# Small columns loaded by head, filling matmuls, and GpSimd's addition over the third key operand behind the first attention's parts

## The chip, the cores and the metric

One Trainium2 chip, one program on its 8 cores, each with its own data. The metric is the device time in microseconds (us) of the slowest core; each kernel is timed several times and the median is compared.

## The reference

A residual stream `x` of 4 x 256 tokens of 128 channels passes four blocks, each behind a layer normalisation without weights. 16 heads of 8 channels throughout:

```
x = x + xattn0(norm(x), ctx, mask0)   # 512 keys; q and k normalised per head (weights qn_*, kn_*), one mask row per batch
x = x + ffn0(norm(x))                 # self-attention over 256 tokens, norm, 8 experts (128 -> 256 -> 128, relu, top 2), norm
x = x + xattn1(norm(x), ctx, ctx, mask1)   # 512 keys, a mask for each query and key
x = x + ffn1(norm(x))                 # 8 experts (128 -> 512 -> 128, gelu, top 1)
```

Every attention is softmax(q k^T + mask) v followed by an output projection with bias. All arithmetic is in float32.

## The kernel before

A core owns 128 queries of one batch. It computes the first cross-attention (attention 0) for all 256 tokens of its batch, because the self-attention (attention 1) needs them as keys; the rest (experts 0, attention 2, experts 1) it does for its own 128. Each engine has its list of instructions written out by hand, in program order, and semaphores between them; PSUM is one tile `PS` of 8 banks of 512 float32.

**The head of the program.** SyncE issues the loads in the order of `load(...)` calls: `fold`, `x`, `keys`, `first` and so on; a pack is one tensor of several weights side by side (`PACKS`). TensorE folds the head-wise centring into the weights (`fold`), projects keys and queries (`project_centred`), and gets the variance of each head by a product with `gmat` (`head_variances`). The rows of `gmat`, `lnw` and of the four bias columns `bk2`, `bk1`, `bq1`, `bq2` are in the order "channel, head"; the kernel works in the order "head, channel". So TensorE multiplies them with a reordered identity (`small_columns`, `bias_column`), and VectorE and ScalarE copy the results out of PSUM bank 3 (`small`, `bias_columns`).

**Parts.** Scores are made in bfloat16 with each operand split in three parts (high, middle, low). For attention 0 ScalarE makes the high parts of keys and queries and the middle part of the keys (`high_part_normed`, `middle_part`), VectorE the remainders, the queries' middle part and both low parts (`rest_normed`, the cast at L864, `low_part` at L707). `parts_ready[0]` (keys) and `parts_ready[1]` (queries) are then signalled, and TensorE lays the parts out as operands (`build`, L998 and L1002; eight pieces of keys, four of queries, moved to SBUF by ScalarE at L525 and VectorE at L723).

**GpSimd** meanwhile fills blanks and selections, multiplies the values by the mask (L437), zeroes the whole key operand of attention 2, `Kop[2]` (L439, 128 x 4096 bfloat16), and adds a column to all of it in place (L442). Behind these in its list stand one reordered weight, the parts of attention 2's keys (L448 to L454), the masks of attention 2 (L456, L457) and the normalisations (L394). When the parts of attention 2's keys are ready, SyncE stores them, reads them back into `Kop[2]` with 12 transfers, and then issues the loads of the second experts.

**Attention.** TensorE takes turns: "max" turns (L1049) make scores whose row maxima VectorE reduces (L736, L738), "rows" turns (L1039) transpose the maxima, which VectorE adds into the query operand (L749). After the first turns the score steps (L1074), ScalarE's exponentials (L539), and the value products (L1099) are interleaved with the other turns:

```
for n in range(steps):
    for turn in range(made, TURNS_MADE[i][n]):
        turn_step(i, turn)
    score_step(i, n)
```

Attention 0 has 24 turns (16 max, 8 rows), attention 1 has 8. `keep_warm(n, bank)` issues n products of zeros (128 x 128 by 128 x 512, bfloat16) into a bank that is free; seven of them stand ahead of attention 0 (`WARM_HEADS`).

Of the kernel before, what the change touches and what calls it, by code (L numbers as in the profile page):

```python
# [9 lines left out]
ACT = mybir.ActivationFunctionType  # L10
# [3 lines left out]
P = 128  # L14
B, SQ, SK, D = 4, 256, 512, 128
OWN = B * SQ // CORES
H, DH = 16, 8
HU = 4
UNITS = H // HU
E = 8  # L20
# [30 lines left out]
    ("first", (("gmat", H), ("lnw", 4), ("wv0", D))),  # L51
    ("first_rows", (("bv0", D), ("bv2", D))),
    ("middle", (("wk2", D), ("bk2", 1), ("wv2", D), ("wo0", D), ("wk1", D), ("bk1", 1), ("wq1", D), ("bq1", 1), ("wv1", D),
# [3 lines left out]
    ("last", (("wq2", D), ("bq2", 1), ("wo2", D), ("affcol", 2), ("gateW0", E), ("gateW1", E))),  # L57
# [87 lines left out]
def build(nc, I, out):  # L145
    ctx = ExitStack()
    with ctx:
# [66 lines left out]
        pack, packs = {}, {}  # L214
        for group, names in PACKS:
            tile = sb(f"pack_{group}", [P, sum(w for _, w in names)])
            packs[group] = tile
# [7 lines left out]
        heads_first, cmat_first = sb("heads_first", [P, P]), sb("cmat_first", [P, D])  # L225
        weights_first = {f"w{n}": sb(f"w{n}_first", [P, D]) for n in ("k2", "k1", "q1", "q2")}
        small = sb("small", [P, H + 4])
        gmat, lnw = small[:, 0:H], small[:, H:H + 4]
        BIASES_OF = ("bk2", "bk1", "bq1", "bq2")
        bias_columns = sb("bias_columns", [P, len(BIASES_OF)])  # L230
        bias = {n: bias_columns[:, c:c + 1] for c, n in enumerate(BIASES_OF)}
# [23 lines left out]
        small_ps, small_ready, biases_ps, biases_ready = sem("small_ps"), sem("small_ready"), sem("biases_ps"), sem("biases_ready")  # L255
        orders_ready, weights_ready = sem("orders_ready"), sem("weights_ready")
# [87 lines left out]
        TOKENS_EARLY, WARM_VALUES = 2, 1  # L344
        VALUE_BANK = (6, 6, 6, 3)
# [4 lines left out]
        @block.sync  # L350
        def _(sp):
            def load(group):
                src = I[group].partition_broadcast(P) if group.endswith("rows") else I[group]
                sp.dma_start(pack[group][:], src).then_inc(loaded[group], 16)
# [8 lines left out]
            load("keys")  # L363
            load("first")
# [24 lines left out]
        def _(pool):  # L389
# [48 lines left out]

            G.memset(Kop[2][:].bitcast(F32), 0.0).then_inc(k2_blank, 1)  # L439
# [22 lines left out]
        def _(act):  # L462
# [45 lines left out]
            def high_part(i, kq):  # L508
                a = A[i]
                act.wait_ge(a.proj_ps[kq], 1)  # L510
                w = (a.keys, a.nq)[kq]
                S.activation(parts[i][kq][:, 0, :], PS[:, kq, 0:w], ACT.Identity,
                             bias=bias[f"b{'kq'[kq]}{i}"]).then_inc(a.hi_ready[kq], 1)
# [83 lines left out]
            act.wait_ge(small_ready, 1)  # L597
# [3 lines left out]
            act.wait_ge(biases_ps, 1)  # L601
            S.copy(bias_columns[:, 0:3], PS[:, 3, 32:35]).then_inc(biases_ready, 1)
            act.wait_ge(A[2].proj_ps[0], 1)
            act.wait_ge(biases_ready, 1)
            S.activation(kfull2[:], PS[:, 6, :], ACT.Identity, bias=bias["bk2"]).then_inc(k2_full, 1)
# [3 lines left out]
            act.wait_ge(biases_ps, 2)  # L609
            S.copy(bias_columns[:, 3:4], PS[:, 3, 35:36]).then_inc(biases_ready, 1)  # L610
# [21 lines left out]
        def _(dve):  # L632
# [62 lines left out]
            def rest_part(i, kq):  # L695

                a = A[i]
                dve.wait_ge(a.hi_ready[kq], 1)
                w = (a.keys, a.nq)[kq]
                V.scalar_tensor_tensor(rest[kq][:, 0:w], PS[:, kq, 0:w], bias[f"b{'kq'[kq]}{i}"], parts[i][kq][:, 0, :],  # L700
                                       ALU.add, ALU.subtract).then_inc(a.rest_ready[kq], 1)
# [140 lines left out]
            V.tensor_copy(cmat_first[:].rearrange("p (h d) -> p h d", d=DH), by_head(cmat)).then_inc(orders_ready, 1)  # L842
            V.tensor_copy(heads_first[:].rearrange("p (h d) -> p h d", d=DH), by_head(ident)).then_inc(orders_ready, 1)
# [6 lines left out]
            dve.wait_ge(small_ps, 1)  # L850
            V.tensor_copy(small[:], PS[:, 3, 0:H + 4]).then_inc(small_ready, 1)
            over_deviation(0)
            dve.wait_ge(small_ready, 1)
# [20 lines left out]
            dve.wait_ge(biases_ready, 1)  # L874
# [23 lines left out]
            dve.wait_ge(biases_ready, 2)  # L898
# [13 lines left out]
        def _(pe):  # L912
# [29 lines left out]

            def small_columns():

                mm(PS[:, 3, 0:H + 4], heads_first[:], packs["first"][:, 0:H + 4], start=True, stop=True).then_inc(small_ps, 1)

            def bias_column(names):

                for n in names:
                    at = 32 + BIASES_OF.index(n)  # L950
                    last = mm(PS[:, 3, at:at + 1], heads_first[:], pack[n], start=True, stop=True)
                last.then_inc(biases_ps, 1)
# [68 lines left out]
            def turn_step(i, n):  # L1021
# [4 lines left out]
                if n >= 2:  # L1026
                    pe.wait_ge(a.turn_done, n - 1)
                else:
                    for j in range(2):
                        bank_left(i, at + j)  # L1030
                    if n == 1:

                        pe.wait_ge(a.v_ready, a.nk)
                        pe.wait_ge(biases_ready, 2)
# [78 lines left out]
            def start_cross0():  # L1113
                build(0, 0, 2)
                build(0, 2, 4)
                turn_step(0, 0)
                turn_step(0, 1)
                build(0, 4, 6)
                build(0, 6, 8)
                turn_step(0, 2)  # L1120
                turn_step(0, 3)
                build(0, 8, 10)
                turn_step(0, 4)
                build(0, 10, 12)
                turn_step(0, 5)
                turn_step(0, 6)

            def start_self():
                build(1, 0, 2)
                build(1, 2, 4)  # L1130
                turn_step(1, 0)
# [21 lines left out]
            def attention(i):  # L1153
# [4 lines left out]
                for n in range(steps):  # L1158
                    for turn in range(made, TURNS_MADE[i][n]):
                        turn_step(i, turn)  # L1160
# [73 lines left out]
            pe.wait_ge(orders_ready, 1)  # L1234
# [5 lines left out]
            pe.wait_ge(loaded["first"], 16)  # L1240
            pe.wait_ge(orders_ready, 2)
            pe.wait_ge(folded_ready[1], 1)
            small_columns()
            pe.wait_ge(small_ready, 1)
            head_variances(0, SK)
            pe.wait_ge(turned, 1)
            project_centred(1, xT, SQ)
            value_products(0, ctxT, 2)
# [3 lines left out]
            bias_column(("bk2", "bk1", "bq1"))  # L1252
# [3 lines left out]
            pe.wait_ge(loaded["last"], 16)  # L1256
            pe.wait_ge(biases_ready, 1)
            bias_column(("bq2",))
# [113 lines left out]
```

## Time and profile before

| | before |
|---|---|
| time, median of 3 runs | 156.06 us (155.1 to 156.78) |
| the profiled execution's own time | 156.82 us |
| span of its slowest core (core 0) | 155.0 us |
| spans of the 8 cores | 148.6 to 155.0 us |
| busy: TensorE / VectorE / ScalarE / GpSimd | 83% / 54% / 48% / 24% of the span |
| TensorE's mean granted clock, core 0 | 0.879 of full speed |

The spans and the rows come from one profiled execution. Engines: PE is TensorE's matmuls, PEld its weight loads, DVE is VectorE, ACT is ScalarE, POOL is GpSimd, SP is SyncE. L707 is line 707 of the kernel. A granted clock of 1.00 is 2.4 GHz, of 0.50 is 1.2 GHz.

### The profile page before, as it was taken

To read this page: it belongs to the slowest core of one execution; us is meant where nothing else is said; L and a number is where in the kernel's file an instruction comes from. 1 tells how busy PE (TensorE), PEld (TensorE's weight loads), DVE (VectorE), ACT (ScalarE), POOL (GpSimd) and SP (SyncE) were. 2 spreads that over 40 slices of the span, in tenths; PEclk is the share of its full clock that TensorE was granted. 3 is DMA by queue.
4 is the path that set the end of the run, shared out by engine and by line. 5 is a ranking of instruction groups with operands and counts; after the bars stand their busy time and mean duration, and the time that the engine had idled before them with its cause. 6 is when DMAs were issued, how large, how long until landed. Compare 5 with 4: busy or idle time off the path is not lost.

```text
span 155.0 us, 2995 instructions; the slowest of 8 cores (148.6 to 155.0 us)
## 1 busy us (share of the span) xinstructions
PE 128.4 (83%) x1150; PEld 74.7 (48%) x1150; DVE 83.9 (54%) x215; ACT 75.0 (48%) x180; POOL 36.8 (24%) x67
## 2 busy tenths in 40 slices
PE   7799960577969887997887998998677899999993
PEld 2579720132323332443544544993332445469993
DVE  2303489946596898224476435855388941442132
ACT  4433470056676788710555830740415656139750
POOL 8984999996000000001000001002000000010000
PEclk9999995555555899999965599999999999999999
DMA  4789920003599981000000000000000000000000
GB/s 134 134 217 269 271 89 0 0 2 138 102 151 280 388 293 51 4 0 0 0 4 0 4 0 0 0 4 0 0 2 0 4 0 4 0 0 6 0 0 17
DMA packets 7182, 9.95 MB, mean 64 GB/s; under 512 B 504, under 2 KB 4480, under 8 KB 7168
## 3 DMA queue, kind: packets, MB, share of 16 engines
q1 hardware_dynamic: 7168, 9.76, 23.6%
q8 instruction: 9, 0.15, 0.4%
q14 instruction: 5, 0.04, 0.1%
HBM read 9.30 MB, written 0.46 MB: 63 GB/s over the span
## 4 chain that ended last, share of the span: by engine, by line
PE 49%; issue 20%; DVE 18%; ACT 6%; DMA 3%; POOL 2%; SPq 1%; POOLq 0%; DVEq 0%; ACTq 0%
PE PS L1206 7%; PE PS L998 7%; PE PS L1215 6%; DVE kparts L707 6%; PE PS L1099 5%; PE PS L1049 5%; DVE mst L736 5%; PE PS L1074 4%; DMA pack_keys<-in_keys 3%; ACT prob L539 2%; PE PS L956 2%; PE PS L935 2%; PE PS L923 2%; PE PS L961 2%; ACT Qop L525 2%
## 5 line engine op out<-in xcount | busy, mean ns | idle before, releaser
L539 ACT ACTIVATE prob<-PS 128x512 f32<-128x512 f32 x56 | 30.6, 595 | 16.0 <-PE PS L1074 15.5
L935 PE MATMUL PS<-warm 128*128 128x512 bf16 x93 | 26.1, 407 | 1.2 <-POOL warm L412 0.9
L394 POOL TENSOR_TENSOR rs<-veps,minus_half 128x1 f32<-128x1 f32 (+1 forms) x5 | 2.9, 578 | 95.6 <-DVE veps L662 95.6
L736 DVE TENSOR_REDUCE mst<-PS 128x2 bf16<-128x1024 f32 x16 | 19.1, 1227 | 7.2 <-PE PS L1049 7.2
L1049 PE MATMUL PS<-Kop,Qop 64*128 64x512 bf16 (+1 forms) x64 | 13.0, 454 | 5.9 <-ACT Qop L525 1.5
L1099 PE MATMUL PS<-prob,Vop 128*9 128x128 f32 (+1 forms) x320 | 16.8, 342 | 0.1
L1074 PE MATMUL PS<-Qop,Kop 64*128 64x128 bf16 (+1 forms) x160 | 13.2, 277 | 1.8 <-ACT prob L539 1.7
L935 PEld LDWEIGHTS PS<-warm 128*128 128x128 bf16 x93 | 9.9, 109 | 9.9 <-issue 2.8
L525 ACT ACTIVATE Kop<-PS,special_k 128x512 bf16<-128x512 f32 x11 | 7.0, 685 | 14.5 <-PE PS L1002 12.1
L577 ACT ACTIVATE hid<-PS,w1s 128x128 f32<-128x128 f32 x48 | 12.9, 376 | 0.5 <-PE PS L1206 0.4
L998 PE MATMUL PS<-kparts,select_k 32*128 32x512 bf16 (+1 forms) x48 | 6.6, 472 | 7.8 <-DVE kparts L707 7.7
L1215 PE MATMUL PS<-w2s,hid 128*128 128x128 f32 x96 | 12.6, 277 | 0.0
L1206 PE MATMUL PS<-xT,w1s 128*128 128x128 f32 x96 | 12.5, 277 | 0.0
L1215 PEld LDWEIGHTS PS<-w2s,hid 128*128 128x128 f32 x96 | 11.5, 192 | 0.3
L1206 PEld LDWEIGHTS PS<-xT,w1s 128*128 128x128 f32 x96 | 11.5, 192 | 0.0
L732 DVE CUSTOM_DVE_ANT_0 junk<-PS,mask_qk 128x512 bf16<-128x512 f32 x16 | 10.2, 686 | 1.1 <-PE PS L1049 1.0
L442 POOL TENSOR_SCALAR Kop<-Kop,special_k 128x4096 bf16<-128x4096 bf16 x1 | 10.6, 10628 | 0.1
L1074 PEld LDWEIGHTS PS<-Qop,Kop 64*128 64x128 bf16 x160 | 6.0, 105 | 9.4 <-issue 7.2
L1099 PEld LDWEIGHTS PS<-prob,Vop 128*9 128x9 f32 x320 | 7.4, 94 | 5.8 <-issue 2.2
L1049 PEld LDWEIGHTS PS<-Kop,Qop 64*128 64x128 bf16 x64 | 3.4, 104 | 12.5 <-DVE mst L736 5.5
L826 DVE SCALAR_TENSOR_TENSOR XB<-PS,gweight,XB 128x128 f32<-128x128 f32 x14 | 4.9, 351 | 8.2 <-PE PS L1215 7.7
L707 DVE TENSOR_TENSOR kparts<-rest_k,kparts 128x512 bf16<-128x512 f32 (+1 forms) x2 | 8.9, 4439 | 0.5 <-ACT kparts L518 0.5
(183 smaller groups left out, 173.2 us busy)
## 6 DMA issues: line engine op xcount, KB each, us to landing
w1s<-in_w SPq DMA_DIRECT2D x1, 2064.0 KB, 13.1
w2s<-in_w SPq DMA_DIRECT2D x1, 2048.0 KB, 18.5
w1s<-in_w SPq DMA_DIRECT2D x1, 1032.0 KB, 10.1
w2s<-in_w SPq DMA_DIRECT2D x1, 1024.0 KB, 13.0
Kop<-kept_k SPq DMA_DIRECT2D x12, 64.0 KB
pack_middle_rows<-in_middle_rows SPq DMA_DIRECT2D x1, 520.0 KB, 9.1
pack_middle<-in_middle SPq DMA_DIRECT2D x1, 449.5 KB, 7.7
kept_k<-kparts SPq DMA_DIRECT2D x1, 384.0 KB, 2.6
```

Of the source, the lines that this page charges most:

```text
L442: G.tensor_scalar(Kop[2][:], Kop[2][:], special[0][:], None, ALU.add).then_inc(k2_blank, 1)
L539: S.activation(prob[:, u % 2, (2 * k + s % 2) * BANK:(2 * k + s % 2 + 1) * BANK], PS[:, score_place(s), :], ACT.Exp, scale=a.exp_scale).th ...
L577: S.activation(hid[:, e % HIDDEN, f, :], PS[:, e % 4, f * P:(f + 1) * P], m.act, bias=w1s[i][:, e, m.ft * P + f:m.ft * P + f + 1]).then_in ...
L707: V.tensor_tensor(parts[i][kq][:, 2, :], rest[kq][:, 0:w], parts[i][kq][:, 1, :], ALU.subtract).then_inc(a.parts_ready[kq], 1)
L736: V.tensor_reduce(mst[:, g, b, ROW_MAX:P:HALF], PS[:, at:at + 2, :], AX.X, ALU.max).then_inc(a.turn_done, 1)
L935: mm(PS[:, bank, :], repeated(P), repeated(BANK), start=True, stop=True)
L998: last = mm(piece_bank(i, n)[:, c, :], select[kq][rows, s, pair, :], parts[i][kq][rows, s, :], start=s == 0, stop=s == PARTS - 1 and not m ...
L1049: last = mm(PS[:, at + j, c * a.keys:(c + 1) * a.keys], Qop[i][head_rows(j), pair, q * P:(q + 1) * P], Kop[i][head_rows(j), pair, :], star ...
L1074: last = mm(PS[:, banks[j], c * a.nq:(c + 1) * a.nq], Kop[i][head_rows(j), pair, (kt + k) * P:(kt + k + 1) * P], Qop[i][head_rows(j), pair ...
L1099: last = mm(PS[32 * h:32 * h + VW, VALUE_BANK[u], 0:a.nq], Vop[i][:, kt, u * HU + h, :], prob[:, u % 2, at:at + a.nq], start=kt == 0, stop ...
L1206: last = mm(PS[:, e % 4, f * P:(f + 1) * P], w1s[i][:, e, f * P:(f + 1) * P], xT[:, 0:P], start=True, stop=True)
L1215: last = mm(PS[:, 4 + e % DOWNS, 0:D], hid[:, e % HIDDEN, f, :], w2s[i][:, e, f * D:(f + 1) * D], start=f == 0, stop=f == m.ft - 1)
```

## The change

1. A new pack `by_head` holds `gmat`, `lnw` and the four bias columns (24 float32 a row, 96 bytes); it is loaded between `keys` and `first`, with its rows taken in the order of heads. `small_columns`, `bias_column`, the reordered identity, the copies out of PSUM and their waits go.
2. GpSimd waits for `A[0].parts_ready[1]` before it zeroes `Kop[2]` and adds to it.
3. Products of zeros are added: three into bank 3 ahead of attention 0's first turn, two into bank 0 ahead of its third, two into bank 6 ahead of its second score step; two into bank 3 ahead of attention 1's first turn, three into bank 6 ahead of its second score step.

```
-    ("first", (("gmat", H), ("lnw", 4), ("wv0", D))),
+    ("by_head", (("gmat", H), ("lnw", 4), ("bk2", 1), ("bk1", 1), ("bq1", 1), ("bq2", 1))),
+    ("first", (("wv0", D),)),
...
+        FILLED = {(0, 1): 2, (1, 1): 3}
...
+                if group == "by_head":
+                    src = src.rearrange("(d h) c -> h d c", h=H)
...
             load("keys")
+            load("by_head")
             load("first")
...
+            pool.wait_ge(A[0].parts_ready[1], 1)
             G.memset(Kop[2][:].bitcast(F32), 0.0).then_inc(k2_blank, 1)
...
-            act.wait_ge(biases_ps, 1)
-            S.copy(bias_columns[:, 0:3], PS[:, 3, 32:35]).then_inc(biases_ready, 1)
             act.wait_ge(A[2].proj_ps[0], 1)
-            act.wait_ge(biases_ready, 1)
...
-            V.tensor_copy(heads_first[:].rearrange("p (h d) -> p h d", d=DH), by_head(ident)).then_inc(orders_ready, 1)
...
-            dve.wait_ge(small_ps, 1)
-            V.tensor_copy(small[:], PS[:, 3, 0:H + 4]).then_inc(small_ready, 1)
             over_deviation(0)
-            dve.wait_ge(small_ready, 1)
+            dve.wait_ge(loaded["by_head"], 16)
...
             def start_cross0():
                 build(0, 0, 2)
                 build(0, 2, 4)
+                keep_warm(3, 3)
                 turn_step(0, 0)
                 turn_step(0, 1)
                 build(0, 4, 6)
                 build(0, 6, 8)
+                pe.wait_ge(A[0].turn_done, 1)
+                keep_warm(2, 0)
                 turn_step(0, 2)
...
             def start_self():
                 build(1, 0, 2)
                 build(1, 2, 4)
+                keep_warm(2, 3)
                 turn_step(1, 0)
...
                 for n in range(steps):
+                    if (i, n) in FILLED:
+                        bank_left(i, 6)
+                        keep_warm(FILLED[i, n], 6)
                     for turn in range(made, TURNS_MADE[i][n]):
...
-            pe.wait_ge(loaded["first"], 16)
-            pe.wait_ge(orders_ready, 2)
-            pe.wait_ge(folded_ready[1], 1)
-            small_columns()
-            pe.wait_ge(small_ready, 1)
+            pe.wait_ge(loaded["by_head"], 16)
             head_variances(0, SK)
             pe.wait_ge(turned, 1)
             project_centred(1, xT, SQ)
+            pe.wait_ge(loaded["first"], 16)
             value_products(0, ctxT, 2)
...
-            bias_column(("bk2", "bk1", "bq1"))
 
             project(2, 0, ctxT, SK, 6)
             turn_deviations(1, SQ)
-            pe.wait_ge(loaded["last"], 16)
-            pe.wait_ge(biases_ready, 1)
-            bias_column(("bq2",))
             keep_warm(WARM_HEADS)
```

## Rows read from the trace of the kernel before

**Rows 1.** The page, span in 40 slices: TensorE's granted clock, busy DMA.

```profile
PEclk9999995555555899999965599999999999999999
DMA  4789920003599981000000000000000000000000
```

**Rows 2.** The chain that ended last: start, duration, what.

```profile
9.84 1.89 PE PS L961 x8
...
15.99 1.26 PE PS L951 x6
...
19.89 0.52 ACT kparts L518
20.43 8.46 DVE kparts L707
...
29.03 1.46 PE PS L998 x6
```

**Rows 3.** Timeline, core 0: start, duration, engine, line, operation.

```profile
17.54 1.80 POOL L439 MEMSET Kop<- 128x2048 f32 x1
19.44 10.63 POOL L442 TENSOR_SCALAR Kop<-Kop,special_k 128x4096 bf16<-128x4096 bf16 x1
...
19.63 0.48 DVE L684 SCALAR_TENSOR_TENSOR centred_q<-centred_q,small,PS 128x256 f32<-128x256 f32 x1 [1.49 <-PE PS L968]
...
29.31 0.90 DVE L864 CAST qparts<-rest_q 128x256 bf16<-128x256 f32 x1
```

**Rows 4.** Timeline, core 2: the same instructions there.

```profile
15.92 0.69 DVE L707 TENSOR_TENSOR kparts<-rest_k,kparts 128x512 bf16<-128x512 f32 x1 [0.32 <-ACT kparts L518]
...
19.05 9.09 DVE L707 TENSOR_TENSOR qparts<-rest_q,qparts 128x256 bf16<-128x256 f32 x1
28.07 0.74 DVE L723 TENSOR_SCALAR Kop<-PS,special_k 128x512 bf16<-128x512 f32 x1
...
18.97 10.63 POOL L442 TENSOR_SCALAR Kop<-Kop,special_k 128x4096 bf16<-128x4096 bf16 x1
```

**Rows 5.** DMA issues: KB each, us to landing.

```profile
mask_raw<-in_mask_row SPq DMA_DIRECT2D x1, 64.0 KB, 4.2
keepraw<-in_mask_col SPq DMA_DIRECT2D x1, 0.5 KB, 5.6
```

**Rows 6.** Timeline, SyncE: issue of the load in 4-byte pieces.

```profile
3.09 0.43 SPq L366 DMA_DIRECT2D keepraw<-in_mask_col  x1
```

**Rows 7.** Timeline, core 0: TensorE ahead of attention 0.

```profile
18.96 0.64 PE L968 MATMUL PS<-pack_fold,squared_q 128*128 128x128 f32 x2
...
19.67 2.06 PE L935 MATMUL PS<-warm 128*128 128x512 bf16 x7
```

**Rows 8.** Timeline, core 0: first turn of attention 0; idle before it in brackets.

```profile
33.12 1.04 PE L1049 MATMUL PS<-Kop,Qop 64*128 64x512 bf16 x4 [0.86 <-ACT Qop L525]
```

**Rows 9.** Timeline, core 0, VectorE: first maxima, then the second, fourth and last rows.

```profile
33.77 2.36 DVE L736 TENSOR_REDUCE mst<-PS 128x2 bf16<-128x1024 f32 x2 [2.00 <-PE PS L1049]
...
43.03 0.41 DVE L749 TENSOR_TENSOR Qop<-PS,Qop 128x256 bf16<-128x256 f32 x1
...
50.41 0.42 DVE L749 TENSOR_TENSOR Qop<-PS,Qop 128x256 bf16<-128x256 f32 x1 [0.62 <-PE PS L1039]
...
61.53 0.42 DVE L749 TENSOR_TENSOR Qop<-PS,Qop 128x256 bf16<-128x256 f32 x1 [0.49 <-PE PS L1039]
```

**Rows 10.** Timeline, core 0, VectorE: output projections of attentions 0 and 1.

```profile
69.46 0.42 DVE L783 TENSOR_TENSOR X<-PS,XB 128x256 f32<-128x256 f32 x1 [1.72 <-PE PS L1183]
...
92.71 0.29 DVE L783 TENSOR_TENSOR XB<-PS,XB 128x128 f32<-128x128 f32 x1 [1.28 <-PE PS L1183]
```

**Rows 11.** Timeline, core 2, VectorE: the same two.

```profile
66.83 0.42 DVE L783 TENSOR_TENSOR X<-PS,XB 128x256 f32<-128x256 f32 x1 [1.72 <-PE PS L1183]
...
87.88 0.29 DVE L783 TENSOR_TENSOR XB<-PS,XB 128x128 f32<-128x128 f32 x1 [1.28 <-PE PS L1183]
```

**Rows 12.** Windows of core 2 through attention 1: busy times, granted clock.

```profile
80.00:82.00 2.00, 1.57 (x38) 0.88 (x38) 1.74 (x4) 1.27 (x4) 0.00 (x0) 1.00 0.00 0
```

More of the change, by code:

```diff
@@ L50 @@
     ("keys", (("ctxT", SK),)),
-    ("first", (("gmat", H), ("lnw", 4), ("wv0", D))),
+    ("by_head", (("gmat", H), ("lnw", 4), ("bk2", 1), ("bk1", 1), ("bq1", 1), ("bq2", 1))),
+    ("first", (("wv0", D),)),
     ("first_rows", (("bv0", D), ("bv2", D))),
-    ("middle", (("wk2", D), ("bk2", 1), ("wv2", D), ("wo0", D), ("wk1", D), ("bk1", 1), ("wq1", D), ("bq1", 1), ("wv1", D),
+    ("middle", (("wk2", D), ("wv2", D), ("wo0", D), ("wk1", D), ("wq1", D), ("wv1", D),
                 ("wo1", D))),
@@ L56 @@
                      ("affine3", D), ("gateB0", E), ("gateB1", E))),
-    ("last", (("wq2", D), ("bq2", 1), ("wo2", D), ("affcol", 2), ("gateW0", E), ("gateW1", E))),
+    ("last", (("wq2", D), ("wo2", D), ("affcol", 2), ("gateW0", E), ("gateW1", E))),
 )
@@ L212, in build @@
         wT = sb("wT", [E, P])
-        pack, packs = {}, {}
+        pack = {}
         for group, names in PACKS:
             tile = sb(f"pack_{group}", [P, sum(w for _, w in names)])
-            packs[group] = tile
             pack[group] = tile
@@ L224, in build @@
         ctxT, ident, cmat = pack["ctxT"], pack["ident"], pack["cmat"]
-        heads_first, cmat_first = sb("heads_first", [P, P]), sb("cmat_first", [P, D])
+        cmat_first = sb("cmat_first", [P, D])
         weights_first = {f"w{n}": sb(f"w{n}_first", [P, D]) for n in ("k2", "k1", "q1", "q2")}
[L227 to L231, printed above, removed]
+        gmat, lnw = pack["gmat"], pack["lnw"]
         b2s = sb("b2s", [E, 2, D])
@@ L353, in load @@
                 src = I[group].partition_broadcast(P) if group.endswith("rows") else I[group]
+                if group == "by_head":
+                    src = src.rearrange("(d h) c -> h d c", h=H)
                 sp.dma_start(pack[group][:], src).then_inc(loaded[group], 16)
@@ L363, in _ @@
             load("keys")
+            load("by_head")
             load("first")
@@ L512, in high_part @@
                 S.activation(parts[i][kq][:, 0, :], PS[:, kq, 0:w], ACT.Identity,
-                             bias=bias[f"b{'kq'[kq]}{i}"]).then_inc(a.hi_ready[kq], 1)
+                             bias=pack[f"b{'kq'[kq]}{i}"]).then_inc(a.hi_ready[kq], 1)
             def middle_part(i, kq):
@@ L596, in _ @@
             centre(1, SQ)
-            act.wait_ge(small_ready, 1)
+            act.wait_ge(loaded["by_head"], 16)
             high_part_normed(0)
             repeat_deviations(1, SQ // P)
-            act.wait_ge(biases_ps, 1)
-            S.copy(bias_columns[:, 0:3], PS[:, 3, 32:35]).then_inc(biases_ready, 1)
             act.wait_ge(A[2].proj_ps[0], 1)
-            act.wait_ge(biases_ready, 1)
-            S.activation(kfull2[:], PS[:, 6, :], ACT.Identity, bias=bias["bk2"]).then_inc(k2_full, 1)
+            S.activation(kfull2[:], PS[:, 6, :], ACT.Identity, bias=pack["bk2"]).then_inc(k2_full, 1)
             middle_part(0, 0)
             high_part_normed(1)
-            act.wait_ge(biases_ps, 2)
-            S.copy(bias_columns[:, 3:4], PS[:, 3, 35:36]).then_inc(biases_ready, 1)
             S.activation(unused[:], eps[:, 0:1], ACT.Exp)
@@ L699, in rest_part @@
                 w = (a.keys, a.nq)[kq]
-                V.scalar_tensor_tensor(rest[kq][:, 0:w], PS[:, kq, 0:w], bias[f"b{'kq'[kq]}{i}"], parts[i][kq][:, 0, :],
+                V.scalar_tensor_tensor(rest[kq][:, 0:w], PS[:, kq, 0:w], pack[f"b{'kq'[kq]}{i}"], parts[i][kq][:, 0, :],
                                        ALU.add, ALU.subtract).then_inc(a.rest_ready[kq], 1)
@@ L941, in fold @@
                 mm(PS[:, 2 + kq, D:D + 1], cmat_first[:], pack[b], start=True, stop=True).then_inc(fold_ps[kq], 1)
[L943 to L952, printed above, removed]
             def project_centred(kq, src, w):
@@ L1119, in start_cross0 @@
                 build(0, 6, 8)
+                pe.wait_ge(A[0].turn_done, 1)
+                keep_warm(2, 0)
                 turn_step(0, 2)
@@ L1239, in _ @@
             turn(N[0])
[L1240 to L1244, printed above, removed]
+            pe.wait_ge(loaded["by_head"], 16)
             head_variances(0, SK)
@@ L1247, in _ @@
             project_centred(1, xT, SQ)
+            pe.wait_ge(loaded["first"], 16)
             value_products(0, ctxT, 2)
```

26 lines of the change are left out of this document (11 added, 15 removed).

## Prediction

> **What bounds the kernel now.** I began with the span in slices, then the chain of waits, then the timelines of VectorE and GpSimd around the chain's longest piece. In slices of 155.0/40 = 3.875 us, the granted clock of TensorE is 0.5 from slice 7 to slice 13, that is from 23.3 to 50.4 us, and 0.5 to 0.6 again from 77.5 to 89.1 us; elsewhere it is full or nearly so [rows 1]. So two stretches run at 1.2 GHz: the first half of attention 0, and attention 1.
>
> The longest piece of the chain is one VectorE instruction, the keys' low part (L707), with 8.46 us from 20.43; the first `build` follows at 29.03 [rows 2]. The same instruction on core 2 takes 0.69 us, as it ran there before GpSimd's addition; on that core the queries' low part, half as large, begins 0.08 us after the addition and takes 9.09 us [rows 4]. The addition takes 10.63 us on both cores [rows 3, 4]. So it is not the subtraction that is slow: VectorE stands still while GpSimd adds over `Kop[2]`. Not every VectorE instruction does. The multiplication that reads one operand from PSUM took 0.48 us inside the addition [rows 3], and the move of an operand piece out of PSUM 0.74 us in its last part [rows 4]. The queries' cast, SBUF to SBUF, took 0.90 us for 256 columns at the addition's end [rows 3]. While VectorE stood still TensorE ran out of work, and its clock fell.
>
> By the Trainium skill (SBUF — State Buffer, Who interferes with whom) a VectorE instruction with two SBUF inputs contends with a GpSimd instruction that reads SBUF, and one with a single SBUF input outside the two-port modes doesn't. By that rule, too, the addition is harmless beside the turns of attention 0, and rows 3 and 4 agree with it.
>
> **Small columns by head.** Products of bias columns (L951) stand on the chain with 1.26 us; TensorE's projection of attention 2's keys comes behind them in its list, then the queries' deviations; ScalarE's middle part of the keys, and so VectorE's low part, come behind that projection in ScalarE's list [rows 2]. All of them move up 1.26 us. The earlier product and copy (L945, L851) lie mostly beside other work, and I count nothing for them.
>
> The new load is the unknown. Its 128 rows of 96 bytes must be in SBUF by 9.84 us, when the variances begin [rows 2]. It is issued where `first` was, ahead of the mask row; the nearest rows are the mask row, 4.2 us from issue to landing, and the 128 pieces of 4 bytes issued right behind it at 3.09 us, 5.6 us [rows 5, 6]. So small pieces cost 1.4 us and one issue (0.43), some 1.9 us in the queue. Issued near 2.1 us with a time to landing between 4.2 and 5.6 us and up to 1.9 more, the load is there between 6.3 and 9.6 us, just ahead of its use. I take no delay; the bounds are 0 and +1 us, which also hold what the loads behind it, up to 1.9 us later, may hold up.
>
> By the Trainium skill (DMA: Bandwidth & Descriptors, Specifications) transfers under 512 bytes are read, modified and written back, which speaks against rows of 96 bytes. Rows 5 and 6 agree that small pieces land late; by that rule the bound of +1 us would be the value, and the sum 1 us higher.
>
> **The addition behind the parts.** Without the hold the keys' low part starts at 19.89 + 0.52 + 0.02 - 1.26 = 19.2 us and takes 0.69 [rows 2, 4], so the keys' parts are ready at 19.9. What is late next is not VectorE but TensorE's own list: the queries' turned deviations end at 18.96 + 0.64 - 1.26 = 18.3, and the seven warming products behind them take 2.06 us [rows 7]; `build` begins at 20.4 us instead of 29.03. That is **-8.6 us**. The queries' parts follow on ScalarE and VectorE: remainder, cast and low part. I take 0.48 us for the first and the last, the row of an instruction over 256 columns, and 0.3 (an estimate, a third of its row) to 0.90 for the cast [rows 3]: ready at 21.2 to 21.8 us. The first `build`, 1.46 us at half clock [rows 2], covers most of that.
>
> GpSimd then waits until about 21.5, zeroes for 1.80 and adds for 10.63 us [rows 3], until 34. Queued behind its wait are a weight, attention 2's key parts, two masks, and through these SyncE's transfers and the loads of the second experts: all some 4 us later than now (21.5 - 17.54). The DMA engines, empty by slice 17 (66 us) [rows 1], are then empty by 70 us; attention 2 and the second experts end the program, in its last 45 us. I cost that at nothing; without that cover it would be 4 us. Beside the addition VectorE now has maxima (from PSUM), rows (one operand from PSUM, one from SBUF) and one move from PSUM. By rows 3 and 4 such instructions aren't held: 0; the upper bound, all 10.63 us, is a rival below.
>
> **Fills and the clock, attention 0.** I mark progress by VectorE's rows turns. From the second (43.03) to the fourth (50.41) at half clock: 7.38 us, 3.69 per group. From the fourth to the eighth (61.53) at full clock: 11.12 us, 2.78 per group [rows 9]. If the clock holds, the two slow groups give 2 x (3.69 - 2.78) = 1.8 us. The opening, from the first `build` (29.03) to the second rows turn, takes 14.0 us [rows 2, 9]. Full clock can shorten it to no less than two groups (5.6) and some 3 us (an estimate; 33.77 - 29.03 = 4.7 now, part of it ScalarE's) that builds and moves take before the first maxima, so 8.6; it need not shorten at all, since ScalarE's moves don't change. I take 11.2, near the middle, because both kinds of wait occur there: the first turn waits 0.86 us for ScalarE [rows 8], the first maxima 2.00 for TensorE [rows 9]. Gain 2.8, bounds 0 to 5.4.
>
> The seven fills cost 2.06/7 = 0.29 us each at full clock [rows 7], twice that at half (an estimate from the ratio of the clocks). Three fall where TensorE waits 0.86 us for ScalarE [rows 8]; without that wait they cost 0.9. The other four, 1.2 us, are within the opening's bounds. Sum for attention 0: **-4.6 us**, bounds +1 to -7.2.
>
> **Attention 1.** From output projection to output projection core 0 takes 92.71 - 69.46 = 23.25 us, core 2 87.88 - 66.83 = 21.05 [rows 10, 11]. Core 2 had its full clock [rows 12] where core 0 lost it [rows 1]. So the clock is worth 2.2 us. Five fills cost 1.5 us at full clock, 2.9 at half, less what lies in waits. Whether they hold the clock no row shows. I take half: **-1.1 us**, bounds +1.5 to -2.2.
>
> **The sum.** 155.0 - 8.6 - 4.6 - 1.1 = 140.7 us of span. The profiled execution lies 1.82 us above its span, which gives 142.5, and 0.76 above the median, which gives 141.7: I say 142.
>
> **The rivals.**
>
> *The fills don't hold the clock.* Speaking for it: from 29 to 50 us TensorE was at work again and the clock stayed at 0.5 [rows 1]. Against it: here the clock is full when the builds begin, where before it had fallen in 7 us without work. If it falls soon after on the slowest core, the opening gains 1 us, the two slow groups nothing, attention 1 nothing, and the fills cost perhaps 1: 156.06 - 8.6 - 1 + 1 = 147.5. That would be the change not doing what it says.
>
> *The clock falls on one of eight cores for a while.* The slowest core sets the time, and of cores 0 and 2, which run the same list, one lost its clock in attention 1 and one didn't [rows 1, 12]. Half of the 5.7 us of clock gains is lost: 144.5.
>
> *All goes at its earliest.* Opening 8.6 and both clocks held: 155.0 - 8.6 - 7.2 - 2.2 = 137.0 of span, 138 at the median.
>
> *The hold moves with the addition (slower).* If maxima and rows are held after all, VectorE stands still from 23.3 to 34 us, and its first maxima come at the 33.8 of before [rows 9]: nothing is won, the clock falls again, and 12 fills at half clock cost 12 x 0.59 = 7.1, less some 4 in waits: 159 us. It decides from a hold of about 10 us; half of one would leave about 150. Against it speak the 0.48 and 0.74 us [rows 3, 4].
>
> **How the numbers follow.** Forecast 0.45 (140.5 to 143.5), part of the clock lost 0.24, fills in vain 0.2, all earliest 0.06, the hold moves 0.03, something unforeseen 0.02. The range from 139 to 147.8 leaves out the last two, most of the earliest case and the tail of the fills in vain, some 0.15. A measurement of this kernel can tell about 1% from no change. Faster by more: 0.95; within: 0.02; slower: 0.03.
>
> **What would show it.** L707 for the keys near 0.7 us on all cores, no L951, `build` at 20 to 21 us behind the warming products; GpSimd's addition at about 23 us with VectorE's maxima and rows unstretched beside it; a granted clock of 1.00 from 23 to 35 us and through attention 1; the second rows turn near 31.6 us and the last near 48. The prediction is wrong if the variances wait for the small load, if a VectorE instruction in attention 0 stretches beside the addition, or if the clock falls between 23 and 35 us on most cores.

## The result, and the profile after

The changed kernel takes 139.52 us (median of 4, 138.76 to 141.75), beside 156.01 us for the kernel before in the same rounds: a ratio of 0.893 [0.885, 0.901]. The forecast was 142.0, its range 139.0 to 147.8. Medians are over all runs, while the ratios and their intervals leave out runs in a slower state of the chip (here the one of 141.75 us). The profiled execution took 138.76 us, with a span of 137.0 us on core 3, the slowest; that of before had 155.0 us, on core 0.

Slices of 137.0/40 = 3.425 us, granted clock and busy DMA, the lines that answer to [rows 1]:

```profile
PEclk9975799997799999999999999999999999999999
DMA  4678984000223999940000000000000000000000
```

The long stretch at half clock is gone, and attention 1 has full clock throughout. Short ones are left in the head (slices 2 to 4; more on it in the last section) and in attention 0 (slices 9 and 10). The transfers end as early as before: from slice 18 (counted from 0) the DMA line is empty, at 61.7 us; in [rows 1] from slice 16, at 62.0.

Timeline of core 3, VectorE (start, duration, operation, idle time before it), answering to [rows 3, 4, 9]:

```profile
17.46 0.69 DVE L702 TENSOR_TENSOR kparts<-rest_k,kparts 128x512 bf16<-128x512 f32 x1 [0.29 <-ACT kparts L518]
...
18.58 0.29 DVE L856 CAST qparts<-rest_q 128x256 bf16<-128x256 f32 x1
18.91 0.42 DVE L702 TENSOR_TENSOR qparts<-rest_q,qparts 128x256 bf16<-128x256 f32 x1
...
21.51 3.67 DVE L731 TENSOR_REDUCE mst<-PS 128x2 bf16<-128x1024 f32 x3 [1.31 <-PE PS L1027]
25.10 0.41 DVE L744 TENSOR_TENSOR Qop<-PS,Qop 128x256 bf16<-128x256 f32 x1
...
27.98 0.42 DVE L744 TENSOR_TENSOR Qop<-PS,Qop 128x256 bf16<-128x256 f32 x1
...
34.58 0.42 DVE L744 TENSOR_TENSOR Qop<-PS,Qop 128x256 bf16<-128x256 f32 x1 [0.52 <-PE PS L1017]
...
45.71 0.42 DVE L744 TENSOR_TENSOR Qop<-PS,Qop 128x256 bf16<-128x256 f32 x1 [0.49 <-PE PS L1017]
46.05 0.41 DVE L862 TENSOR_TENSOR XB<-X,pack_middle_rows 128x256 f32<-128x256 f32 x1
...
53.64 0.42 DVE L778 TENSOR_TENSOR X<-PS,XB 128x256 f32<-128x256 f32 x1 [1.72 <-PE PS L1168]
...
74.66 0.29 DVE L778 TENSOR_TENSOR XB<-PS,XB 128x128 f32<-128x128 f32 x1 [1.27 <-PE PS L1168]
```

GpSimd beside it, core 3:

```profile
19.39 1.80 POOL L439 MEMSET Kop<- 128x2048 f32 x1 [2.11 <-DVE qparts L702]
21.29 10.63 POOL L442 TENSOR_SCALAR Kop<-Kop,special_k 128x4096 bf16<-128x4096 bf16 x1
```

And TensorE ahead of attention 0, core 3, answering to [rows 2, 7]:

```profile
16.04 0.44 PE L947 MATMUL PS<-pack_fold,squared_q 128*128 128x128 f32 x2
16.32 1.69 PE L925 MATMUL PS<-warm 128*128 128x512 bf16 x7
18.30 0.82 PE L977 MATMUL PS<-kparts,select_k 32*128 32x512 bf16 x6 [0.29 <-DVE kparts L702]
```

The reader should see three things. The keys' low part takes 0.69 us where it took 8.46, because the addition no longer runs beside it. The addition still takes 10.63 us, from 21.29 to 31.92, and the maxima and rows inside that time have the lengths they have outside it (1.2 us for one maximum, 0.41 or 0.42 for rows). And the marks of the prediction can be set against each other, core 0 before against core 3 after:

| us | before | after | change | forecast |
|---|---|---|---|---|
| first `build` begins | 29.03 | 18.30 | -10.73 | -8.6 |
| opening, to the second rows turn | 14.00 | 9.68 | -4.32 | -2.8 |
| second to fourth rows turn | 7.38 | 6.60 | -0.78 | -1.8 |
| fourth rows turn to first output projection | 19.05 | 19.06 | +0.01 | 0 |
| attention 1, projection to projection | 23.25 | 21.02 | -2.23 | -1.1 |
| from there to the end | 62.29 | 62.34 | +0.05 | 0 |
| span | 155.0 | 137.0 | -18.0 | -14.3 |

The medians differ by 16.5 us, not 18.0: the profiled execution of after is at the fast end of its kernel, that of before 0.8 us above its median.

Where the time came from is seen better from the mean over all eight cores, since the core that ends last changes from execution to execution. The same marks, read from the timelines of each core, averaged, for the main experiments too (described below):

| mean of 8 cores, us | second rows turn at | opening | second to fourth rows | attention 1 | span |
|---|---|---|---|---|---|
| before | 40.91 | (split by the hold) | 7.28 | 22.51 | 152.1 |
| before, columns alone | 41.26 | (split by the hold) | 7.34 | 21.99 | 151.9 |
| before, fills alone | 39.78 | (split by the hold) | 6.18 | 21.05 | 148.2 |
| before, addition alone | 30.85 | 10.30 | 7.04 | 21.59 | 140.7 |
| after without fills | 28.16 | 10.42 | 7.20 | 21.78 | 138.2 |
| after | 27.26 | 9.71 | 6.21 | 21.02 | 135.6 |

(On six cores of before, cores 2 to 7, the first `build` comes early, at 15.8 to 18.9 us, and the next one waits for the queries' parts, which are held there in place of the keys' low part. So a mean opening says nothing for the kernels with the addition in its old place.)

### The profile page after: what moved, and what is told of

Its sections match the earlier page's. It is cut to its first block, busy times and chain, and to the rows that moved or that the text cites. A ratio compares the mean times of both kernels' runs of the same rounds, so it can differ in the third digit from the quotient of the medians.

```text
span 137.0 us, 2991 instructions; the slowest of 8 cores (133.6 to 137.0 us)
## 1 busy us (share of the span) xinstructions
PE 118.9 (87%) x1152; PEld 68.8 (50%) x1152; DVE 75.2 (55%) x213; ACT 74.8 (55%) x178; POOL 36.7 (27%) x67
## 4 chain that ended last, share of the span: by engine, by line
PE 44%; issue 23%; DVE 17%; ACT 8%; DMA 3%; POOL 2%; SPq 1%; POOLq 0%; DVEq 0%; ACTq 0%
PE PS L1191 8%; PE PS L1200 7%; DVE mst L731 6%; PE PS L1077 5%; PE PS L925 4%; PE PS L1027 4%; DMA pack_keys<-in_keys 3%; PE PS L977 3%; ACT prob L539 3%; PE PS L1052 3%; DVE mst L733 2%; PE PS L940 2%; POOL rs L393 2%; PE PS L935 2%; DVE XB L821 1%
## 5 line engine op out<-in xcount | busy, mean ns | idle before, releaser
L925 PE MATMUL PS<-warm 128*128 128x512 bf16 x105 | 29.0, 398 | 1.6 <-POOL warm L411 0.9
L925 PEld LDWEIGHTS PS<-warm 128*128 128x128 bf16 x105 | 10.5, 105 | 11.6 <-issue 2.5
L1077 PE MATMUL PS<-prob,Vop 128*9 128x128 f32 (+1 forms) x320 | 16.0, 328 | 0.2 <-ACT prob L539 0.2
L1052 PE MATMUL PS<-Qop,Kop 64*128 64x128 bf16 (+1 forms) x160 | 11.3, 243 | 2.1 <-ACT prob L539 2.0
L1027 PE MATMUL PS<-Kop,Qop 64*128 64x512 bf16 (+1 forms) x64 | 10.7, 371 | 2.4 <-DVE mst L731 1.3
L1052 PEld LDWEIGHTS PS<-Qop,Kop 64*128 64x128 bf16 x160 | 5.2, 95 | 8.7 <-issue 7.2
L752 DVE RECIPROCAL rden<-PS 128x4 f32<-128x4 f32 (+1 forms) x12 | 2.2, 187 | 11.7 <-PE PS L1087 11.7
L467 ACT COPY xT<-PS 128x256 f32<-128x256 f32 (+1 forms) x4 | 1.3, 316 | 13.2 <-PE PS L908 13.2
L744 DVE TENSOR_TENSOR Qop<-PS,Qop 128x256 bf16<-128x256 f32 x16 | 6.7, 420 | 2.7 <-PE PS L1017 2.5
```

The source lines that it names most:

```text
L925: mm(PS[:, bank, :], repeated(P), repeated(BANK), start=True, stop=True)
L1027: last = mm(PS[:, at + j, c * a.keys:(c + 1) * a.keys], Qop[i][head_rows(j), pair, q * P:(q + 1) * P], Kop[i][head_rows(j), pair, :], star ...
L1052: last = mm(PS[:, banks[j], c * a.nq:(c + 1) * a.nq], Kop[i][head_rows(j), pair, (kt + k) * P:(kt + k + 1) * P], Qop[i][head_rows(j), pair ...
L1077: last = mm(PS[32 * h:32 * h + VW, VALUE_BANK[u], 0:a.nq], Vop[i][:, kt, u * HU + h, :], prob[:, u % 2, at:at + a.nq], start=kt == 0, stop ...
```

## The experiments

Ratios are to the kernel before, run in the same rounds on the same chip; its medians there were 156.52, 156.77 and 156.55 us.

**The addition alone.** The kernel before with one line more:

```
+            pool.wait_ge(A[0].parts_ready[1], 1)
             G.memset(Kop[2][:].bitcast(F32), 0.0).then_inc(k2_blank, 1)
```

> The kernel before with the addition alone moved: GpSimd waits for the queries' parts of attention 0; small columns and fills as before. Theory (the hold is lifted, and the fills are needed for the clock): L707 for the keys 0.7 us on every core, first build near 21 us instead of up to 29, but the clock falls in attention 0's opening and in attention 1 on most cores; 145 to 148 us. Rival (TensorE keeps its clock by itself once it no longer runs dry): opening near 9.8 us as in the changed kernel, attention 1 still 23 us on some cores; 142 to 143 us.

Measured: 145.07 us, ratio 0.928 [0.924, 0.932]. The time is the theory's, the way there only partly: the opening is as short as 9.45 to 10.5 us on seven cores without any fill, and attention 1 takes 21.0 to 21.7 us on all cores, though the clock falls there on seven (granted 0.57 to 0.80 in some window of 4 us). In attention 0 the clock falls later than the theory had it. Windows of core 0 (busy time of PE, PEld, DVE, ACT, POOL, then the granted clock, DMA share, GB/s):

```profile
26.00:30.00 4.00, 3.05 (x34) 1.17 (x28) 3.75 (x5) 3.23 (x6) 4.00 (x1) 0.93 0.02 4
30.00:34.00 4.00, 3.21 (x28) 1.27 (x24) 2.92 (x4) 2.84 (x6) 4.00 (x1) 0.50 0.00 0
```

**The columns alone.** The kernel before with part 1 of the change, no wait, no fills.

> The changed kernel without its wait on GpSimd and without its fills, that is the kernel before with the small columns loaded by head. Theory: the addition holds VectorE as before and begins when GpSimd's own list gets there, so the columns' 1.3 us disappear in the hold: 155 to 156.5 us. Rival (the columns count by themselves): first build and everything behind it 1.3 to 2 us earlier, 154 us or less.

Measured: 155.99 us, ratio 0.997 [0.994, 1.000], not told from no change. What the columns win ahead of the addition is lost in the hold, which moves to another instruction. VectorE of core 0:

```profile
18.88 10.61 DVE L855 CAST qparts<-rest_q 128x256 bf16<-128x256 f32 x1
```

The keys' low part runs ahead of the hold (from 17.76, 0.69 us), and the queries' cast, 0.29 us without it, takes 10.61. It has one SBUF input; the Trainium skill (SBUF — State Buffer, Who interferes with whom) names casts among the instructions that can run in a mode that takes both ports, and this one's hold agrees.

**The fills alone.** The kernel before with the twelve products of part 3 (the first three behind a wait for the bias columns, which lie in the same bank).

```
+                pe.wait_ge(biases_ready, 2)
+                keep_warm(3, 3)
                 turn_step(0, 0)
```

> The kernel before with the twelve fills alone (the three in bank 3 behind the wait for the last bias column). Theory: in attention 0 the clock has already fallen when the first fill comes, so the seven there win nothing and cost up to 1 us at half clock; the five in attention 1 hold the clock and bring its 23 us to 21: 154 to 155.5 us. Rival (fills also bring a fallen clock back): attention 0's opening and slow groups shorten by several us: 150 to 152 us.

Measured: 152.38 us, ratio 0.973 [0.969, 0.977]; between the two. Attention 1 takes 21.04 to 21.06 us on all cores, which both had. But the groups of attention 0 shorten too, from 7.28 to 6.18 us in the mean: with fills a clock that has already fallen comes back. Windows of core 3:

```profile
28.00:32.00 4.00, 3.01 (x20) 1.22 (x20) 3.38 (x5) 0.69 (x1) 3.91 (x4) 0.50 0.00 0
32.00:36.00 4.00, 4.00 (x27) 0.92 (x23) 1.81 (x2) 1.26 (x2) 3.68 (x5) 0.50 0.22 85
36.00:40.00 4.00, 3.70 (x32) 1.25 (x30) 2.49 (x4) 3.47 (x6) 1.47 (x1) 0.79 0.22 61
...
44.00:48.00 4.00, 2.62 (x38) 1.11 (x36) 3.72 (x5) 3.79 (x8) 0.00 (x0) 0.94 0.81 206
```

From 28 to 36 us it is 0.50, as in [rows 1]; from 36 on it is higher, where in [rows 1] it stays at 0.5 until 50 us. That the seven fills of attention 0 win nothing once the clock is low, as the theory had it, is wrong.

**The change without its fills.**

```
-                keep_warm(3, 3)
...
-                keep_warm(2, 0)
...
-                keep_warm(2, 3)
...
-        FILLED = {(0, 1): 2, (1, 1): 3}
+        FILLED = {}
```

> The changed kernel without its twelve fills. Theory (the fills hold the clock in both attentions): opening 12 to 14 us instead of 9.7, the next two groups 7.4 instead of 5.9, attention 1 up to 23 us on some cores: 144 to 147 us. Rival (only attention 1 needs them): opening 9.7, attention 1 23: 141 to 142 us. Rival (none is needed): 139 to 140 us.

Measured: 142.66 us, ratio 0.917 [0.909, 0.924], below the theory's 144 to 147: the opening is long on two cores only, and attention 1 takes 23 us on one. With it the change splits, in the order in which the parts were added: addition -11.4 us (156.5 to 145.1), columns on top -2.4 (to 142.7), fills -3.1 (to 139.5). By the ratios it is -11.3, -1.7 and -3.7, so the last two are known to about 1 us. In the table of means the fills' share lies in the groups (-0.99), attention 1 (-0.76) and the opening (-0.71). Core 2 of this kernel, the windows in which it loses its clock in both attentions:

```profile
22.00:26.00 4.00, 3.78 (x38) 1.47 (x36) 3.66 (x4) 3.71 (x8) 4.00 (x1) 0.79 0.05 15
26.00:30.00 4.00, 2.59 (x22) 1.39 (x24) 3.37 (x5) 3.23 (x6) 4.00 (x2) 0.50 0.00 0
30.00:34.00 4.00, 4.00 (x36) 1.14 (x32) 2.71 (x3) 2.17 (x4) 3.77 (x6) 0.50 0.00 0
...
62.00:66.00 4.00, 3.66 (x43) 1.90 (x40) 2.54 (x4) 2.10 (x4) 0.00 (x0) 0.50 0.00 0
```

**An instruction with two SBUF inputs beside the moved addition.** The claim that the addition is harmless in its new place rests on which instructions VectorE has there. In the changed kernel `XB = X + bo0` runs behind attention 0's turns (L862, 0.41 us); here it is moved behind the first rows turn.

```
+                    if (i, n) == (0, 3):
+                        dve.wait_ge(loaded["middle_rows"], 16)
+                        count(V.tensor_tensor(XB[:], X[:], pack["bo0"].unsqueeze(1).to_broadcast([P, 2, D]), ALU.add))
...
-            dve.wait_ge(loaded["middle_rows"], 16)
-            link(V.tensor_tensor(XB[:], X[:], pack["bo0"].unsqueeze(1).to_broadcast([P, 2, D]), ALU.add))
+            sync()
```

> The changed kernel with VectorE's addition of the residual and the output bias (two SBUF inputs, 256 columns, 0.41 us) moved from behind attention 0's turns to just behind the first rows turn, that is beside GpSimd's addition. Theory (an instruction with two SBUF inputs stands still until the addition is nearly over, one with an operand from PSUM doesn't): it takes 4 to 6 us, the turns behind it come that much later, 143 to 146 us. Rival (the hold depends on which began first, or on the parts' tensors): 0.4 us, 139 to 141 us.

Measured: 146.73 us, ratio 0.940 [0.935, 0.945], 7 us slower than the changed kernel. VectorE of core 5, then GpSimd:

```profile
26.02 0.41 DVE L744 TENSOR_TENSOR Qop<-PS,Qop 128x256 bf16<-128x256 f32 x1
26.36 5.04 DVE L772 TENSOR_TENSOR XB<-X,pack_middle_rows 128x256 f32<-128x256 f32 x1
31.32 2.35 DVE L731 TENSOR_REDUCE mst<-PS 128x2 bf16<-128x1024 f32 x2
```

```profile
22.22 10.63 POOL L442 TENSOR_SCALAR Kop<-Kop,special_k 128x4096 bf16<-128x4096 bf16 x1
```

Rows turns of the same shape, with one input in PSUM, pass at 0.41 us, and the addition with both inputs in SBUF is held for 5.04. TensorE then runs out of work and its clock falls; the same core's windows:

```profile
28.00:32.00 4.00, 0.00 (x0) 0.00 (x0) 4.00 (x2) 0.65 (x2) 4.00 (x1) 0.82 0.00 0
32.00:36.00 4.00, 3.10 (x18) 0.86 (x18) 3.02 (x4) 1.69 (x4) 3.77 (x6) 0.50 0.00 0
```

So the hold costs 4.7 us of opening (14.41 in the mean of the cores instead of 9.71) and then 1.2 in the next two groups (7.45 instead of 6.21).

**An instruction with one SBUF input in that place**, a maximum over `X` whose result nobody uses.

```
+                    if (i, n) == (0, 3):
+                        count(V.tensor_reduce(unused2[:], X[:], AX.X, ALU.max))
```

> The changed kernel with a VectorE maximum over the residual stream (one SBUF input, 256 columns, its result unused) just behind the first rows turn, where the run with two SBUF inputs had its addition. Theory (one SBUF input isn't held): 0.3 to 0.4 us beside GpSimd's addition, 139 to 140.5 us. Rival (whatever reads SBUF alone is held): 4 to 6 us and 143 to 147 us.

Measured: 139.93 us, ratio 0.893 [0.887, 0.898]. VectorE of core 6, with GpSimd's addition running from 22.43 to 33.06:

```profile
26.56 0.41 DVE L772 TENSOR_REDUCE unused<-X 128x2 f32<-128x256 f32 x1
```

It isn't held. The two instructions differ in operation too; that the operation doesn't decide it, the rows turns show, which add as the held one does, with one operand in PSUM. The two runs agree with the Trainium skill (SBUF — State Buffer, Who interferes with whom): two SBUF inputs contend with a GpSimd instruction that reads SBUF; one, outside the two-port modes, doesn't.

**The changed kernel again**, as a measure beside the next two.

> The changed kernel as it is, to stand beside the others on one chip. Both theories: 139 to 141 us.

Measured: 139.35 us, ratio 0.892 [0.888, 0.895].

**Fills in the head of the program.** What sets the time now is mostly when the first `build` begins: 15.7 to 19.3 us by core, with nearly equal ways from there. On the five late cores the variances of the keys take 1.71 to 1.86 us, on the others 1.04. To see whether TensorE's clock is behind it, four products of zeros are added there.

```
+            keep_warm(3)   # ahead of the wait for the keys
...
+            keep_warm(1)   # behind the turned tokens
```

> The changed kernel with three more fills while TensorE waits for the keys and one while it waits for their squares. In the changed kernel the products of the head (variances, values, projections) take about twice as long on the cores that begin attention 0 late as on the others, though the granted clock reads 1.00 on all. Theory (these cores' TensorE still runs at 1.2 GHz in the head, and steady work releases it): first build near 16 us on all cores instead of 18 to 19 on five of them, 136.5 to 138.5 us. Rival (the late cores are late because their loads land late): first build unchanged, 139 to 141 us, up to 0.5 us more for the fills themselves.

Measured: 138.97 us, ratio 0.886 [0.882, 0.891]; not told apart from the changed kernel's. The head's products have full speed, and the slowest core waits elsewhere. TensorE of core 0:

```profile
8.46 1.04 PE L940 MATMUL PS<-pack_by_head,squared_k 128*128 128x16 f32 x8 [0.43 <-ACT squared_k L488]
...
9.87 1.05 PE L918 MATMUL PS<-pack_first,pack_keys 128*128 128x128 f32 x8
...
15.34 2.05 PE L913 MATMUL PS<-pack_keys,wk_first 128*128 128x512 f32 x2 [3.19 <-POOL wk_first L401]
```

It waits 3.19 us for the weight of attention 2's keys, which GpSimd reorders once `middle` has landed, 9.9 us after its issue.

**Those, and more fills in attention 0** (two ahead of the third and of the fourth score step).

```
-        FILLED = {(0, 1): 2, (1, 1): 3}
+        FILLED = {(0, 1): 2, (0, 2): 2, (0, 3): 2, (1, 1): 3}
```

> The same with two fills more ahead of each of attention 0's third and fourth score steps, where three cores of the changed kernel lost their clock for a while. Theory: the two groups between the second and the fourth rows turn take 5.9 us on all cores instead of 6.6 to 6.75 on three, up to 0.7 us less than with the early fills alone where such a core is the slowest. Rival (TensorE is the bound there): each pair costs up to 0.4 us, the same time or 0.5 us more.

Measured: 140.1 us, ratio 0.892 [0.887, 0.897]. The two groups take 5.93 us on all eight cores, and nothing is won: the first `build`, up to 20.7 us, sets the time.

**The weight earlier, with and without the early fills.** `wk2` moves from the pack `middle` to `first`, and GpSimd reorders it as soon as that has landed; the wait for the rest of `middle` moves behind the warming products.

```
-    ("first", (("wv0", D),)),
+    ("first", (("wv0", D), ("wk2", D))),
...
+            pool.wait_ge(loaded["first"], 16)
+            weights_by_head("wk2")
...
             keep_warm(WARM_HEADS)
+            pe.wait_ge(loaded["middle"], 16)
```

With the early fills:

> The kernel with early fills, and the key weight of attention 2 loaded with the small first pack instead of the middle pack. With the early fills TensorE's products of the head run at full speed on all cores, but on the two slowest it waits 3.2 us for GpSimd's copy of that weight, which waits for the middle pack. Theory: that wait goes, first build at 16 to 18 us on all cores, 136.5 to 138 us. Rival (something else in the head is as late): 138.5 to 139.5 us as with the early fills alone.

Without:

> The changed kernel with that weight loaded early and without the early fills. Theory (both limits bind, the clock in the head on some cores and the weight on others): first build still 18 to 19.3 us on several cores, 138.5 to 139.5 us. Rival (the weight alone is the limit): 136.5 to 138 us.

Measured: 137.98 us with them (137.08 to 138.6), ratio 0.881 [0.876, 0.886]; 139.17 without (138.85 to 140.99), ratio 0.889 [0.885, 0.893]. Together the two edits beat both kernels; each alone is within its uncertainty of the changed kernel, for the other limit takes its place. (The intervals of the pair and of the early fills alone overlap, so the last 1 us between them is not certain.) TensorE of core 1 with both edits, the head's products at full speed and no wait for the weight:

```profile
11.57 1.05 PE L920 MATMUL PS<-pack_first,pack_keys 128*128 128x128 f32 x8
...
13.72 1.10 PE L915 MATMUL PS<-pack_keys,wk_first 128*128 128x512 f32 x2
```

## Why the prediction was right, and where it wasn't

The forecast of the time came out 2.5 us too high, and part of its nearness is luck: three gains were taken too small (by 2.1, 1.5 and 1.1 us in the table) and one too large (by 1.0).

**The hold and its end: right in kind, too small.** The addition was the cause, and it goes: -11.4 us for that line alone. The first `build` comes at 18.2 to 19.3 us on the five late cores, not at 20.4. On core 3 the queries' turned deviations begin at 16.04 instead of 18.96 - 1.26 = 17.70, and from there to `build` it takes 2.26 us instead of 2.7.

Of the first difference 1.42 us lies ahead of the variances (8.42 against 9.84 [rows 2]). That is spread between cores and executions, not the change: in the mean of the cores they begin at 8.59 us after and at 8.66 before (8.5 to 9.5 in the other runs). So "nothing" for the earlier product and copy stands. Behind the variances the way is 1.50 us shorter (9.12 to 7.62) where 1.26 was said: the products of the bias columns had held TensorE from 15.83 to 17.11 us, 1.28, and most of the rest is the variances themselves, 1.71 us against 1.89.

The second difference is a term that the prediction carried over unchanged. The seven warming products take 1.69 us; in [rows 7] they took 2.06, which it read as their time at full clock. (So its price of a fill, 0.29 us, was too high as well: 1.69 / 7 is 0.24, and the three fills ahead of the first turn take 0.82 us on core 3.) With the old columns such a group (of six or seven) took 1.94 to 3.15 us on 13 of 24 cores (before, the addition alone, the fills alone), with the columns by head over 1.7 on 10 of 80 (all ten profiles). Nine of these ten come behind a wait of 1.5 to 3.5 us, eight for the weight of attention 2's keys and one for the queries' squares. So the columns win up to 1 us more by what TensorE's speed is behind them, which fits their being worth more than 1.3 us with the addition. The speed is the clock's: on core 0 with the addition alone the row reads 0.50 beside the slow group. Why the clock comes back later with the old list, no run tells apart. TensorE of that core, then its window:

```profile
18.41 0.64 PE L969 MATMUL PS<-pack_fold,squared_q 128*128 128x128 f32 x2
18.84 0.42 PE L952 MATMUL PS<-pack_last,heads_first 128*128 128x1 f32 x2
19.51 2.77 PE L936 MATMUL PS<-warm 128*128 128x512 bf16 x6 [0.24 <-issue]
22.21 1.00 PE L999 MATMUL PS<-kparts,select_k 32*128 32x512 bf16 x6
```

```profile
18.00:22.00 4.00, 3.76 (x11) 1.57 (x10) 2.29 (x5) 3.13 (x6) 0.18 (x1) 0.50 0.61 205
```

A stretch at half clock was missed here. The prediction took the clock to be full outside attentions 0 and 1, as [rows 1] reads. But the variances' eight products took 1.89 us on core 0 [rows 2], and on cores 0, 1 and 7 of before, against 1.03 to 1.06 on the other five: on those three TensorE ran these products at about half speed. Neither the sum nor a rival has a term for it, and with the hold gone it goes with a late first `build` on five cores.

What is late next was named wrongly for core 3: `build` waits 0.29 us for the keys' low part, not for the warming products. On core 1 it follows the warming products without a wait. The two are nearly level.

**The small load: right.** SyncE's issue on core 3:

```profile
2.12 0.63 SPq L352 DMA_DIRECT2D pack_by_head<-in_by_head  x1
```

and its landing, from the DMA issues of that core:

```profile
pack_keys<-in_keys SPq DMA_DIRECT2D x1, 256.0 KB, 4.8
...
pack_by_head<-in_by_head SPq DMA_DIRECT2D x1, 12.0 KB, 4.4
```

It is there at 2.12 + 4.4 = 6.5 us, and the variances begin at 8.42, waiting for the squares. Rows of 96 bytes land no later than the keys' long rows. The rule of the Trainium skill (DMA: Bandwidth & Descriptors, Specifications) on transfers under 512 bytes, by which the sum would have been 1 us higher, shows no cost here.

**No hold in the new place: right, and now shown from both sides** by the instruction with two SBUF inputs (5.04 us) and that with one (0.41).

**What is queued behind GpSimd's wait: right that it costs nothing.** It moves 1.85 us (19.39 against 17.54), not 4, because the parts were ready sooner.

**The opening: the size was off, and the reason was partly wrong.** 9.7 us on every core, where 11.2 was taken between 8.6 and 14. It was put down to fills that hold the clock. Without fills it is 10.42 in the mean, and only two cores show a long one (11.6 and 12.8); so the fills are 0.7 of the 4.3 us. With the addition alone it is already 10.30. That the rest comes from a clock that is still full when the `build` begins fits the window of the addition alone (0.93 from 26 to 30 us), but wasn't tried by itself.

**The two groups after it: too large a gain.** 5.56 us was a floor from groups at full clock; five cores reach 5.93, three 6.60 to 6.75, because the clock does fall there on some. Windows of core 3:

```profile
27.00:31.00 4.00, 2.56 (x28) 1.08 (x30) 3.55 (x4) 3.67 (x8) 4.00 (x1) 1.00 0.00 0
31.00:35.00 4.00, 3.88 (x38) 1.25 (x38) 3.31 (x5) 2.46 (x5) 3.77 (x6) 0.68 0.00 0
35.00:39.00 4.00, 3.69 (x48) 1.35 (x50) 3.41 (x5) 3.58 (x8) 3.83 (x3) 0.89 0.26 102
```

This is the rival in which one of the cores loses its clock for a while; it happened, for 0.7 us and not for 2.9 on the slowest core. The fills don't hold the clock on every core: in the repeat of the changed kernel core 1, an early one, takes 8.02 us for these groups, with a granted clock of 0.50 from 26 to 34 us.

**Attention 1: half where the whole was to be had.** 21.02 us on all eight cores, the value of [rows 11]. The run with fills and the old order of GpSimd gives it (21.04 to 21.06), and so do all those with fills and the new one: the fills do hold the clock there, and lie in waits. But part of the gain needs no fill: in the mean of the cores attention 1 falls from 22.51 us to 21.59 with the addition alone, although the clock still falls on seven cores, and why it costs less there is not shown. Behind addition and columns the fills are worth 0.76 us.

**The rivals.** That the fills are in vain is refuted twice: they are worth 3.1 us on top of the other two parts and 4.1 alone. Its argument, that the clock stayed at 0.5 before although TensorE was at work again, was read rightly from [rows 1], but with a few fills the clock came back in the same place. Its time was wrong as well: with no fills at all it is 142.7 us, not 147.5. That the hold moves with the addition needs an instruction that this kernel doesn't have there; moved in, it cost 7 us.

## What to carry to other kernels

When an instruction takes ten times its usual time on one engine, look for the long one that begins and ends with it on the other, and then list, for the new place, which operands every neighbour reads from where. An instruction ahead of a hold can be made faster for nothing: its gain appears once the hold is gone, so price such parts together (the columns: nothing that can be told from noise alone, some 2 us with the addition). And once a stretch is level on all cores, the spread of the stretch before it is what the slowest core shows; two limits lay there, and only with both removed did the time clearly fall.

## What was not expected of the hardware

In the head of the program the granted clock reads 1.00 on cores 0 and 1 alike, yet the same products take nearly twice as long on core 1. TensorE of core 0 of the changed kernel:

```profile
8.15 1.04 PE L940 MATMUL PS<-pack_by_head,squared_k 128*128 128x16 f32 x8 [0.47 <-ACT squared_k L488]
```

and of core 1, with its window:

```profile
9.45 1.86 PE L940 MATMUL PS<-pack_by_head,squared_k 128*128 128x16 f32 x8 [0.44 <-ACT squared_k L488]
```

```profile
10.00:14.00 4.00, 4.00 (x18) 3.82 (x18) 0.55 (x1) 1.45 (x4) 2.62 (x5) 1.00 0.94 279
```

On core 4 the same products take the same 1.86 us, and there the row shows the lower clock beside them:

```profile
8.66 1.86 PE L940 MATMUL PS<-pack_by_head,squared_k 128*128 128x16 f32 x8 [0.44 <-ACT squared_k L488]
```

```profile
8.00:12.00 4.00, 3.56 (x16) 3.19 (x15) 0.55 (x1) 2.08 (x6) 3.45 (x6) 0.50 0.86 251
```

Core 3, with 1.71 us, reads 0.65 from 8 to 10 us and 0.50 from 10 to 14. With four products more ahead of them they take 1.03 or 1.04 us on all eight cores. So products of this length go with the lower clock; that core 1 ran at it too, and its record leaves it out, is the likely reading, which its own record can't prove. Durations, not the clock's row alone, are what to read there.

The hold of an instruction with two SBUF inputs ended before the addition's recorded end: in the run that moved one in at 31.40 us, against 32.85, and in the kernel before by 1.2 to 1.5 us on all seven cores where a low part was held. The Trainium skill (SBUF — State Buffer, SBUF: two separate sides) has the shared ports taken for the whole instruction, which this record doesn't show. A held cast does end with the addition: with the columns alone on core 0 it ends at 18.88 + 10.61 = 29.49 us, the addition at 29.34. That speaks against a record of GpSimd that ends late; why two inputs are let go earlier, no run here tells. GpSimd's row there:

```profile
18.63 10.71 POOL L441 TENSOR_SCALAR Kop<-Kop,special_k 128x4096 bf16<-128x4096 bf16 x1
```
